# Transformer layer on eight cores: epsilon moved to DVE, one root for each GpSimd step, and new orders of steps on four engines

### What does this kernel compute?

```python
x = x + gnn(layernorm(x), adj)      # 4 heads of 64: softmax(mask(q k^T / 8)) v, then @ Wo + bo
x = x + ffn(layernorm(x))

# gnn: q, k, v = x @ Wq, x @ Wk, x @ Wv; masked where adj is False
# layernorm: (x - mean) / sqrt(var + 1e-5)
# ffn, for the tokens of expert e:
#   n = layernorm(x) * ln_g + ln_b          (normalised again, with its own 1e-5)
#   a = n @ attn_w.T + attn_b + x
#   h = gelu(a @ fc1_w[e].T + fc1_b[e])     (256 -> 1024)
#   y = h @ fc2_w[e].T + fc2_b[e]           (1024 -> 256)
#   out = gelu(y @ next_w.T + next_b)
```

### What was edited?

The lists of PE, ACT, DVE and POOL are ordered anew; the steps in them are the same. The request of b_next goes ahead of those of w_sq and b_o. The addition of epsilon to the variance goes from GpSimd (in the step of the roots) to DVE (in the step of the statistics). On GpSimd the power of -1/2 of the second norm, one instruction over both parts, becomes two instructions, each with a semaphore of its own: first the part that n needs, then the part that y needs.

```diff
@@ -36,104 +36,104 @@
 ]
 PE_ORDER = [
     ('xT', 0, 0), ('warm', 0, 0), ('warm', 0, 0), ('warm', 0, 0), ('xT', 0, 1), ('warm', 0, 0),
-    ('warm', 0, 0), ('qk', 0, 0), ('qk', 0, 2), ('scores', 0, 0), ('v', 0, 0), ('scores', 0, 1),
-    ('qk', 0, 3), ('scores', 0, 2), ('turn', 0, 0), ('xT', 1, 0), ('xT', 1, 1), ('turn', 0, 1),
-    ('scores', 0, 3), ('turn', 0, 2), ('v', 0, 1), ('scores', 0, 4), ('turn', 0, 3), ('turn', 0, 4),
-    ('scores', 0, 5), ('qk', 1, 0), ('turn', 0, 5), ('turn', 0, 6), ('qk', 1, 1), ('scores', 0, 6),
-    ('turn', 0, 7), ('values', 0, 0), ('scores', 0, 7), ('turn', 0, 8), ('turn', 0, 9), ('values', 0, 1),
...
+    ('warm', 0, 0), ('qk', 0, 0), ('qk', 0, 2), ('scores', 0, 0), ('qk', 0, 3), ('scores', 0, 1),
+    ('v', 0, 0), ('scores', 0, 2), ('turn', 0, 0), ('turn', 0, 1), ('xT', 1, 0), ('scores', 0, 3),
+    ('turn', 0, 2), ('v', 0, 1), ('scores', 0, 4), ('turn', 0, 3), ('xT', 1, 1), ('scores', 0, 5),
+    ('turn', 0, 4), ('turn', 0, 5), ('qk', 1, 0), ('scores', 0, 6), ('turn', 0, 6), ('turn', 0, 7),
+    ('qk', 1, 1), ('values', 0, 0), ('scores', 0, 7), ('turn', 0, 8), ('turn', 0, 9), ('values', 0, 1),
+    ('scores', 1, 0), ('turn', 0, 10), ('qk', 1, 2), ('scores', 1, 1), ('turn', 0, 11), ('turn', 0, 12),
...
 ACT_ORDER = [
     ('wqkv', 0, 0), ('x', 0, 0), ('wqkv', 0, 1), ('x', 0, 1), ('wqkv', 0, 2), ('k', 0, 0),
-    ('q', 0, 0), ('exp', 0, 0), ('q', 0, 1), ('v', 0, 0), ('bnext', 0, 0), ('exp', 0, 1),
-    ('exp', 0, 2), ('exp', 0, 3), ('wsq', 0, 0), ('k', 0, 1), ('split', 0, 0), ('x', 1, 0),
-    ('exp', 0, 4), ('exp', 0, 5), ('split', 0, 1), ('split', 0, 2), ('v', 0, 1), ('exp', 0, 6),
...
+    ('q', 0, 0), ('q', 0, 1), ('wsq', 0, 0), ('exp', 0, 0), ('k', 0, 1), ('wsq', 0, 2),
+    ('exp', 0, 1), ('exp', 0, 2), ('exp', 0, 3), ('split', 0, 0), ('v', 0, 0), ('x', 1, 0),
+    ('exp', 0, 4), ('split', 0, 1), ('exp', 0, 5), ('exp', 0, 6), ('exp', 0, 7), ('split', 0, 2),
+    ('wattn', 0, 0), ('split', 0, 3), ('v', 0, 1), ('x', 1, 1), ('exp', 0, 8), ('split', 0, 4),
...
 DVE_ORDER = [
     ('stats1', 0, 0), ('stats1', 0, 1), ('normx', 0, 0), ('normx', 0, 1), ('wqkv', 0, 0), ('x', 0, 0),
-    ('wqkv', 0, 1), ('x', 0, 1), ('wqkv', 0, 2), ('stats1', 1, 0), ('k', 0, 0), ('q', 0, 0),
-    ('stats1', 1, 1), ('mask', 0, 0), ('mask', 0, 1), ('normx', 1, 0), ('normx', 1, 1), ('invert', 0, 0),
-    ('mask', 0, 2), ('mask', 0, 3), ('invert', 0, 1), ('q', 0, 1), ('invert', 0, 2), ('v', 0, 0),
-    ('mask', 0, 4), ('mask', 0, 5), ('split', 0, 0), ('invert', 0, 3), ('k', 0, 1), ('mask', 0, 6),
-    ('mask', 0, 7), ('invert', 0, 4), ('split', 0, 1), ('invert', 0, 5), ('split', 0, 2), ('mask', 0, 8),
...
+    ('wqkv', 0, 1), ('x', 0, 1), ('stats1', 1, 0), ('k', 0, 0), ('q', 0, 0), ('normx', 1, 0),
+    ('wqkv', 0, 2), ('mask', 0, 0), ('mask', 0, 1), ('stats1', 1, 1), ('invert', 0, 0), ('mask', 0, 2),
+    ('mask', 0, 3), ('invert', 0, 1), ('q', 0, 1), ('invert', 0, 2), ('k', 0, 1), ('invert', 0, 3),
+    ('mask', 0, 4), ('mask', 0, 5), ('split', 0, 0), ('v', 0, 0), ('x', 1, 0), ('mask', 0, 6),
+    ('mask', 0, 7), ('normx', 1, 1), ('split', 0, 1), ('invert', 0, 4), ('invert', 0, 5), ('mask', 0, 8),
+    ('mask', 0, 9), ('invert', 0, 6), ('split', 0, 2), ('split', 0, 3), ('x', 1, 1), ('mask', 0, 10),
...
 POOL_ORDER = [
-    ('roots1', 0, 0), ('roots1', 0, 1), ('masks', 0, 0), ('roots1', 1, 0), ('roots1', 1, 1), ('divide', 0, 0),
-    ('fc1', 0, 0), ('divide', 0, 1), ('divide', 0, 2), ('fc1', 0, 1), ('fc1', 0, 2), ('divide', 0, 3),
-    ('divide', 0, 4), ('divide', 0, 5), ('divide', 0, 6), ('divide', 0, 7), ('masks', 1, 0), ('divide', 0, 8),
-    ('fc1', 0, 3), ('divide', 0, 9), ('xbo', 0, 0), ('divide', 0, 10), ('divide', 0, 11), ('divide', 0, 12),
-    ('divide', 0, 13), ('divide', 0, 14), ('fc2', 0, 0), ('fc2', 0, 1), ('divide', 0, 15), ('divide', 1, 0),
-    ('o', 0, 0), ('divide', 1, 1), ('fc2', 0, 2), ('divide', 1, 2), ('divide', 1, 3), ('wsq', 0, 0),
-    ('divide', 1, 4), ('o', 0, 1), ('divide', 1, 5), ('fc2', 0, 3), ('divide', 1, 6), ('divide', 1, 7),
-    ('divide', 1, 8), ('roots2', 0, 0), ('roots2', 0, 1), ('divide', 1, 9), ('xbo', 1, 0), ('divide', 1, 10),
-    ('divide', 1, 11), ('divide', 1, 12), ('wsq', 0, 2), ('divide', 1, 13), ('divide', 1, 14), ('divide', 1, 15),
-    ('o', 1, 0), ('o', 1, 1), ('roots2', 1, 0), ('roots2', 1, 1),
+    ('roots1', 0, 0), ('roots1', 0, 1), ('masks', 0, 0), ('roots1', 1, 0), ('divide', 0, 0), ('divide', 0, 1),
+    ('divide', 0, 2), ('roots1', 1, 1), ('fc1', 0, 0), ('divide', 0, 3), ('divide', 0, 4), ('divide', 0, 5),
+    ('divide', 0, 6), ('xbo', 0, 0), ('divide', 0, 7), ('divide', 0, 8), ('divide', 0, 9), ('divide', 0, 10),
+    ('divide', 0, 11), ('fc1', 0, 1), ('masks', 1, 0), ('divide', 0, 12), ('divide', 0, 13), ('divide', 0, 14),
+    ('wsq', 0, 0), ('divide', 0, 15), ('o', 0, 0), ('divide', 1, 0), ('divide', 1, 1), ('fc1', 0, 2),
+    ('fc1', 0, 3), ('divide', 1, 2), ('divide', 1, 3), ('divide', 1, 4), ('o', 0, 1), ('divide', 1, 5),
+    ('divide', 1, 6), ('roots2', 0, 0), ('divide', 1, 7), ('divide', 1, 8), ('roots2', 0, 1), ('divide', 1, 9),
+    ('divide', 1, 10), ('divide', 1, 11), ('divide', 1, 12), ('divide', 1, 13), ('fc2', 0, 0), ('divide', 1, 14),
+    ('divide', 1, 15), ('xbo', 1, 0), ('o', 1, 0), ('wsq', 0, 2), ('fc2', 0, 1), ('fc2', 0, 2),
+    ('o', 1, 1), ('fc2', 0, 3), ('roots2', 1, 0), ('roots2', 1, 1),
 ]
 
 def at(per_batch, batch, k):
@@ -268,7 +268,7 @@
         ident_made, halves_made = sem("ident_made"), sem("halves_made")
         mask_done = sem("mask_done")
         eps_done = [sem(f"eps_done{i}") for i in range(2)]
-        rstd_done = [sem(f"rstd_done{i}") for i in range(2)]
+        x_rstd_done, n_rstd_done, y_rstd_done = sem("x_rstd_done"), sem("n_rstd_done"), sem("y_rstd_done")
         xbo_done = sem("xbo_done")
         wo_lo_done, wnext_lo_done = sem("wo_lo_done"), sem("wnext_lo_done")
         fc1_lo_done, fc2_lo_done = sem("fc1_lo_done"), sem("fc2_lo_done")
@@ -388,9 +388,9 @@
             sp.dma_start(adj_words[:, 0], adj_d[0]).then_inc(adj_in[0], 16)
             load_x(1)
             sp.dma_start(cols[:], columns).then_inc(cols_in, 16)
+            sp.dma_start(bnext_f32[:], b_next).then_inc(bnext_in, 16)
             sp.dma_start(w_raw_sq, w_sq.rearrange("w (c p) n -> p w c n", p=P)).then_inc(wsq_in, 16)
             sp.dma_start(bo_rows[:], b_o.partition_broadcast(P)).then_inc(bo_in, 16)
-            sp.dma_start(bnext_f32[:], b_next).then_inc(bnext_in, 16)
             sp.dma_start(adj_words[:, 1], adj_d[1]).then_inc(adj_in[1], 16)
 
             def load_fc1(b, j):
@@ -825,6 +825,13 @@
                 for t in tiles:
                     last = V.bn_aggr(moments[:, 2 * b + which, t, :], stats[:, which, t, :])
                 last.then_inc(moments_done[which], 1)
+                tt = slice(HALF * u, HALF * (u + 1))
+                variance = moments[:, 2 * b + which, tt, 1]
+                wait_alone(dve, moments_done[which], at(2, b, u), dve_passed)
+                last = V.tensor_scalar(var_eps[:, 2 * b + which, 0, tt], variance, EPS, None, ALU.add)
+                if which == LN2:
+                    last = V.tensor_scalar(var_eps[:, 2 * b + which, 1, tt], variance, 1.0 + EPS, EPS * EPS, ALU.mult, ALU.add)
+                last.then_inc(eps_done[which], 1)
 
             def x_stats(b, u):
                 wait_alone(dve, x_in[b][u], 16, dve_passed)
@@ -841,14 +848,14 @@
                                     rstd[:, 2 * b + which, part, t:t + 1], ALU.subtract, ALU.mult).then_inc(done, 1)
 
             def normalise_x(b, u):
-                dve.wait_ge(rstd_done[LN1], at(2, b, u))
+                dve.wait_ge(x_rstd_done, at(2, b, u))
                 if b > 0 and u == 0:
 
                     dve.wait_ge(xT_ready, at(2, b - 1, 1))
                 scale_rows(b, u, LN1, normed, 0, xn_done)
 
             def normalise_y(b, u):
-                dve.wait_ge(rstd_done[LN2], at(2, b, u))
+                dve.wait_ge(y_rstd_done, at(2, b, u))
                 if u == 0:
 
                     dve.wait_ge(*((xT_ready, 2 * BATCHES) if b == 0 else (nT_ready, at(DC, b - 1, DC - 1))))
@@ -857,7 +864,7 @@
             def normalise_n(b, u):
 
 
-                dve.wait_ge(rstd_done[LN2], at(2, b, u))
+                dve.wait_ge(n_rstd_done, at(2, b, u))
                 if b > 0 and u == 0:
 
                     dve.wait_ge(nT_ready, at(DC, b - 1, DC - 1))
@@ -999,25 +1006,19 @@
             def low_part(dst, src, hi, done):
                 G.tensor_tensor(dst, src, f32(hi), ALU.subtract).then_inc(done, 1)
 
-            def reciprocal_roots(b, u, which):
+            def reciprocal_root(b, u, which, part, done):
 
                 tt = slice(HALF * u, HALF * (u + 1))
-                wait_alone(pool, moments_done[which], at(2, b, u), pool_passed)
-                parts = 1 if which == LN1 else 2
```

(86 more changed lines are left out.)

### What did one profiled run look like?

How to read it: one execution, slowest core, us unless ns; L and a number is a source line. 1 busy time by engine, 2 the same in 40 slices (tenths; PEclk the granted TensorE clock), 3 DMA queues, 4 the chain that set the end, 5 groups by cost and what they waited for, 6 DMA issues and landing times.

```text
span 151.3 us, 2439 instructions; the slowest of 8 cores (147.1 to 151.3 us)
## 1 busy us (share of the span) xinstructions
PE 142.3 (94%) x796; PEld 111.1 (73%) x796; DVE 103.6 (69%) x260; ACT 94.7 (63%) x190; POOL 64.8 (43%) x93
## 2 busy tenths in 40 slices
PE   6999983979999999998999999999999999999991
PEld 2477742847678676987777888889888888888891
DVE  1788974679999888999999655737863335532153
ACT  3063497298869968966499997792334498614331
POOL 2418419939977999797074633031600000000000
PEclk9999999699999999999999999999999999999999
DMA  4799830000080000000000000000000000000015
GB/s 140 196 270 214 212 121 0 0 0 0 4 256 25 0 0 2 4 0 0 0 0 4 0 0 0 0 2 4 2 0 0 0 0 4 0 0 0 35 41 202
DMA packets 6510, 6.58 MB, mean 44 GB/s; under 512 B 481, under 2 KB 6242, under 8 KB 6498
## 3 DMA queue, kind: packets, MB, share of 16 engines
q1 hardware_dynamic: 6498, 6.43, 15.2%
HBM read 5.38 MB, written 1.05 MB: 43 GB/s over the span
## 4 chain that ended last, share of the span: by engine, by line
PE 73%; DMA 11%; DVE 9%; issue 2%; POOL 2%; ACT 1%; SPq 1%; DVEq 0%
PE work_ps L422 26%; PE pT_ps L542 8%; PE score_ps L598 7%; PE pT_ps L598 7%; DMA w_raw<-in_w_fc 7%; PE score_ps L531 6%; PE o_ps L556 5%; PE o_ps L557 5%; DMA w_raw<-in_w_qkv 4%; PE work_ps L615 3%; PE work_ps L439 2%; DVE xT_lo L813 2%; PE work_ps L618 1%; DVE probs L898 1%; DVE wqkv_split L813 1%
## 5 line engine op out<-in xcount | busy, mean ns | idle before, releaser
L1044 POOL TENSOR_SCALAR probs<-probs,inv_total 128x512 f32<-128x512 f32 x32 | 21.9, 694 | 15.0 <-DVE inv_total L906 14.9
L695 ACT ACTIVATE probs<-probs,shift 128x512 f32<-128x512 f32 x32 | 22.9, 720 | 4.2 <-DVE shift L898 4.1
L813 DVE TENSOR_TENSOR pT_lo<-pT_ps,pT_hi 128x512 fp32r<-128x512 f32 x32 | 21.6, 681 | 4.7 <-ACT pT_hi L651 4.5
L898 DVE CUSTOM_DVE_ANT_0 probs<-score_ps,mask 128x512 f32<-128x512 f32 x32 | 21.2, 682 | 4.5 <-PE score_ps L531 4.2
L813 DVE TENSOR_TENSOR wqkv_split<-hid,qk 128x512 fp32r<-128x512 f32 x16 | 11.0, 688 | 16.4 <-ACT qk L651 16.3
L651 ACT ACTIVATE pT_hi<-pT_ps 128x512 fp32r<-128x512 f32 x32 | 18.4, 594 | 5.7 <-PE pT_ps L542 4.6
L542 PE MATMUL pT_ps<-ident,probs 128*128 128x128 f32 x128 | 18.8, 282 | 3.2 <-POOL probs L1044 2.6
L542 PEld LDWEIGHTS pT_ps<-ident,probs 128*128 128x128 f32 x128 | 14.6, 143 | 8.5 <-POOL probs L1044 4.6
L766 ACT ACTIVATE hid<-work_ps,cols 128x512 f32<-128x512 f32 x16 | 11.0, 685 | 10.9 <-PE work_ps L422 10.6
L531 PE MATMUL score_ps<-qk 64*128 64x512 f32 x96 | 16.0, 439 | 0.6 <-DVE shift L898 0.5
L556 PE MATMUL o_ps<-pT_hi,v_cat 128*128 128x512 f32 x32 | 13.3, 415 | 0.2 <-DVE o_f L927 0.2
(11 more groups left out here) (111 smaller groups left out, 329.6 us busy)
## 6 DMA issues: line engine op xcount, KB each, us to landing
w_raw<-in_w_fc SPq DMA_DIRECT2D x2, 1024.0 KB, 8.7
x_rows<-in_x SPq DMA_DIRECT2D x4, 256.0 KB, 5.3
w_raw<-in_w_qkv SPq DMA_DIRECT2D x3, 256.0 KB, 5.8
hid<-in_w_sq SPq DMA_DIRECT2D x1, 768.0 KB, 8.2
adj_words<-in_adj SPq DMA_DIRECT2D x2, 256.0 KB, 8.7
out<-mask SPq DMA_DIRECT2D x4, 128.0 KB, 1.7
out<-n_rows SPq DMA_DIRECT2D x4, 128.0 KB, 1.8
bo_rows<-in_b_o SPq DMA_DIRECT2D x1, 128.0 KB, 10.4
```

Source lines behind the costliest of these rows:

```text
L695: A(probs[:, i, :], probs[:, i, :], ACT.Exp, bias=shift[:, i:i + 1], scale=-1.0, accum_out=total[:, i:i + 1]).then_inc(exp_done, 1)
L813: V.tensor_tensor(dst, src, f32(hi), ALU.subtract).then_inc(done, 1)
L898: V.tensor_tensor_reduce(out=probs[:, i, :], in0=score_ps[g % 2][:], in1=mask[:, b, t, :], scale=-SCALE, scalar=3.0e38, op0=ALU.add, op1=A ...
L1044: G.tensor_scalar(probs[:, i, :], probs[:, i, :], inv_total[:, i:i + 1], 1.0, ALU.mult, ALU.mult).then_inc(probs_done["pool"], 1)
```

### What were the times without the change?

| what | value |
|---|---|
| time, median of 3 runs | 152.59 us (152.3 to 153.19) |
| the profiled execution's own time | 152.99 us |
| its span, slowest core (5) | 151.3 us |
| spans of cores 0 to 7 | 147.9, 148.6, 147.1, 150.6, 149.1, 151.3, 147.2, 149.0 us |
| mean granted clock | 0.989 on cores 3 and 5, 1.000 on the others |
| busy on core 5: PE / DVE / ACT / POOL | 142.3 / 103.6 / 94.7 / 64.8 us |

### Faster or slower?

Run time went down by 1.2%.

The kernel after takes 150.91 us (median; before 152.59 us). The ratio to the kernel before is 0.9875, with a 95% interval of 0.9826 to 0.9923: 1.25% faster. The profiled execution took 150.06 us. One of the five executions took 164.16 us, with four cores at a granted clock of 0.83 to 0.87; it counts in the median but not in the ratio, and the median of the other four is 150.51 us.

The account below looks back on a forecast made before the run. TensorE was taken to set the end, with mostly its idle time before 34 us movable. The terms summed as 4.3 - 1.5 - 0.3 = 2.5 us off, giving 150.1 us, range 148.3 to 153.0.

Parts of the forecast that it names:

- what can move is mostly its idle time before 34 us: TensorE on the slowest core: busy almost without a break from 34 us on, its matmuls unchanged, so mostly earlier idle time can move.
- TensorE's early wait of 2.58 us for GpSimd and the lost clock: Core 5 before 34 us: new lists remove the 2.6 us wait and 1.7 us for the clock, 4.3 us off; core 3 the same.
- The expert weights are requested 4 to 5 us later: Request follows V weights' low part, now behind q, k and third x tiles on DVE; landing estimated at 22 to 24 us.
- That costs 1 to 1.5 us of waiting: Fourth division on GpSimd, behind the first fc1 split: late expert weights add 1 to 1.5 us of new waiting.
- Epsilon on DVE and the split roots cost under 0.3 us: Eight short steps added on DVE, one root of 0.71 us becomes two: under 0.3 us on TensorE's path.
- b_next moves nothing: The request of b_next, moved by the change, was forecast to move nothing.
- The prediction's way to a slower kernel: Later weights hold the fourth division so long that all cores stall and lose the clock, about 154 us; slower given 0.17.

### Why was the prediction right, and where it was not?

**The main cause.** The kernel got 1.25% faster mainly because the new order of steps on GpSimd no longer puts a wait for the expert weights in front of the divisions that TensorE needs. Moving the three fc1 splits behind later divisions in the old kernel, with nothing else changed, gave 150.76 us, ratio 0.988. Putting only the first split back ahead of the second division in the new kernel gave 156.59 us, ratio 1.023. Letting the same weights land sooner in the old kernel, by requesting one 256 KB load behind them, gave 150.53 us, ratio 0.985. The measured gain is what is left of a larger one: the new lists alone are worth 2.7% (148.66 us, ratio 0.9726), and the addition of epsilon on DVE gives 1.3% back (with epsilon put back on GpSimd and nothing else changed the new kernel took 148.82 us, ratio 0.9747).

**TensorE bounds the kernel, and what can move is mostly its idle time before 34 us: right, with one thing left out.** From 90 to 130 us it is busy 40.00 of 40 us before and after. That passed over the stretch around 60 to 72 us, where TensorE follows DVE. On core 5 it is busy 11.40 us there before, 11.18 us after, and 11.95 us with the new lists alone.

**TensorE's early wait of 2.58 us for GpSimd and the lost clock are removed: right.** No core waits for GpSimd's divisions after the change, and core 5 has a granted clock of 1.00 in 24 to 34 us, where it had 0.72 and 0.90. The size, 4.3 us off core 5, is near what the lists alone show: its span goes from 151.3 to 146.9 us. With only the three splits moved it goes to 148.0 us, and TensorE is then busy 1.0 us less in 34 to 60 us than before (24.87 instead of 25.84 us). The stretch at the lower clock came after TensorE had been idle for want of probabilities. With the split put back ahead, TensorE was busy 1.91 of 4 us in 20 to 24 us on core 2, and the clock was 0.50 (1.2 GHz) in the next four. The Trainium skill, "TensorE: Matmul & The Clock Gate", section "What's actually happening", says that throttled is the default state and that activity releases it; the trace agrees.

**The expert weights are requested 4 to 5 us later: right. That costs 1 to 1.5 us of waiting: wrong.** The request moved from 11.37 to 16.25 us on core 5. But GpSimd reached the first split only at 22.13 to 23.05 us on the eight cores, behind three divisions and a root, and waited nothing there. I had set the landing at 22 to 24 us. With the split put back ahead of the second division, and the request as late, it could start at 20.49 to 22.74 us, so the weights were there by then. The term was worth 0.

**Epsilon on DVE and the split roots cost under 0.3 us: wrong, and this is the step that failed.** It measured about 2.0 us: with epsilon on DVE the ratio to the kernel before is 0.9875, and with it on GpSimd and all else the same 0.9747, a difference of 1.28% of 152.6 us (medians 150.91 and 148.82 us). I counted a short instruction by its own length. The trace of the new kernel shows what it costs in a list that is worked through in order: on core 5 DVE goes on 0.48 to 0.79 us after the start of an aggregation, against 0.16 to 0.17 us without epsilon, since the addition waits for the semaphore of the aggregation. Over the last six of the eight steps that is 3.65 - 0.99 = 2.7 us of DVE. Two of them stand in front of what TensorE needs next: it waits 0.67 us for a score tile's mask at 20.8 us and 0.77 us for V's low part at 69.6 us. Behind the first of them stands also an idle stretch of DVE of 0.51 us, on all eight cores, for which the profile shows no wait; with epsilon on GpSimd it is gone, and why it comes with epsilon on DVE stays open. Where the rest of the 2.0 us lies, some 0.6 us, is not shown. It may go with the clock: two of the four executions of the new kernel that are compared have cores at a mean of 0.989 with spans of up to 149.2 and 149.8 us, and in twelve executions of the new lists with epsilon on GpSimd no core is under 0.995. What makes the clock drop there was not traced. In the old lists epsilon, the roots and b_next were moved together, and that made the kernel 1.0% slower.

The Trainium skill, "VectorE: DVE Perf Modes", section "The DRAIN you can't avoid", says that in a chain of eight copies a semaphore after each costs nothing extra. For a step of two elements that waits for what the step before wrote, this trace shows a cost: 0.40 us from the start of the aggregation to that of the addition, against 0.17 us to a step that does not read it. Here the measurement decides.

**b_next moves nothing: right, as far as the runs tell.** With the new lists and epsilon on GpSimd, the ratio is 0.9747 with the early b_next request and the second root in, and 0.9726 without either; the intervals overlap.

**The sum.** It said 4.3 - 1.5 - 0.3 = 2.5 us off, or 150.1 us, and 1.7 us off was measured (152.59 - 150.91; by the ratio 1.9 us). The gross gain held (4.2 us with the lists alone, 152.89 - 148.66), though it had been worked out from one wait and its clock on the slowest core, and the lists change more than that wait. The two costs were wrong in opposite ways, 1.5 us too much for the late weights and 1.7 us too little for epsilon, and nearly cancelled. So it is in part luck that the time came out near.

**The prediction's way to a slower kernel**, in which the late weights stall all cores and the time is about 154 us, did not come about, since three divisions stood ahead of the split. It is real: with the split put back ahead of the second division it did come, at 156.59 us and with a lower clock on all eight cores.

**What stays open.** The position of the splits alone gives 1.2% of the lists' 2.7%. The rest comes only with the other new orders. Against the kernel with only the splits moved, the best core is 1.7 us shorter with all new lists (145.8 against 147.5 us), and TensorE is busy some 0.8 us more in 34 to 60 us and 0.5 us more in 60 to 72 us. The 0.8 us is a hole that the bare move opens (25.84 us busy before it, 24.87 us with it, 25.68 us with all new lists, on core 5), so the position of the splits may be worth more within lists that fit it than its 1.2% says. Which steps of the lists do that was not isolated. The second root and b_next were not run apart from each other.

### What carries over to other kernels?

In a list that one engine works through in order, put a step that waits for a load behind the work that the bounding engine needs next, and compare the cores: where spans rise with one wait, core by core, the landing of one load sets the slowest core, and thus the time. Price a short dependent instruction by the distance between the starts of its neighbours, and not by its own duration; an engine that is 69% busy over the span (DVE before; 72% after) can be full just where it matters. When a change bundles several parts, run each alone, since a gain of 1.25% can be one of 2.7% with about half taken back.

### What did the runs show of the hardware that was not expected?

- A two-element addition on DVE took 0.17 us by its own row, or 0.42 to 0.43 us in some. The step of one such addition (first norm) or two (second norm) took 0.31 to 0.62 us of DVE's time on core 5, since the addition waited for the semaphore of the statistics and started 0.40 us after they did.
- Requesting a 256 KB load behind the weights instead of ahead of them, on the same queue, brought the earliest and the latest start of the first split forward by 0.7 and 1.5 us (19.58 to 18.86 us, 22.27 to 20.78 us). The Trainium skill, "DMA: Bandwidth & Descriptors", paragraph "HWDGE ordering", says that each DMA engine takes its descriptors in ring order, and this agrees.
- On GpSimd the power of two elements took about 0.7 us and that of four 1.03 to 1.09 us, so two roots apart (1.36 us in most rows) cost only 0.3 us more than both together.
